# Token stage of a vision tower: squares once per row of cells, another order of work on GpSimd and VectorE

## What was changed

Two neighbouring units share a row of cells (the upper unit's second row is the next unit's first). So far ScalarE squared both rows of each unit and GpSimd added both. Now each row is squared once, and its sum stays in one of two buffers, chosen by `(a + b) % 2`; four half units are left of six in a pair. GpSimd forms the roots of the tile behind ahead of the slot's square sums. VectorE finishes the tile behind (`t1`) at the start of a slot, then forms waves or cell sums, then the normed tile (`t2`), then waits for the current tile and takes its statistics (`t0`); before, the parts of `t0`, `t1` and `t2` were interleaved between common drains, with waves and cell sums in front of them.

```diff
@@ scalar
-            def squares(u, b, loads, a, used=None):
+            def squares(u, b, loads, a, half, used=None):
...
-                act.wait_ge(sq_free, 2 * u + a + 1)
+                act.wait_ge(sq_free, half + 1)
...
-                    nc.scalar.activation(sqs[:, a], src[:, 0:NA], ACT.Square)
+                    nc.scalar.activation(sqs[:, (a + b) % 2], src[:, 0:NA], ACT.Square)
...
-                        if pos < 3 and not begin:
-                            u, b, loads = UNIT_AT[(pos + 1) // 2]
-                            squares(3 * r + u, b, 16 * r + loads, (pos + 1) % 2, 2 * r + 1 if b < 2 else None)
-                        if pos in (4, 5):
-                            u, b, loads = UNIT_AT[2]
-                            squares(3 * r + u, b, 16 * r + loads, pos % 2, 2 * r + 2)
-                        if pos == 6:
-                            squares(3 * r + 4, 2, 16 * r + 32, 0)
+                    if pos < 2 and not (isinstance(r, int) and r == 0):
+                        squares(3 * r + 1, 2, 16 * r + 16, pos, 4 * r + 2 + pos)
+                    if not (isinstance(r, int) and r == 3):
+                        if pos == 3:
+                            squares(3 * r + 2, 1, 16 * r + 16, 1, 4 * r + 4, 2 * r + 1)
+                        if pos == 5:
+                            squares(3 * r + 3, 0, 16 * r + 32, 1, 4 * r + 5, 2 * r + 2)
@@ gpsimd
             def slot(at):
+                if (tile := at(1)):
+                    older = back(tile[0], tile[1], (3, 3, 3, 7, 4, 4, 4)[tile[1]])
+                    if older:
+                        pool.wait_ge(xh_set, number(older) + 1)
+                    roots(number(tile), tile[1] % 4)
                 if (tile := at(0)):
...
-                    elif pos < 6:
-                        u, b, _ = UNIT_AT[pos // 2]
-
-                        pool.wait_ge(tok_mm, 7 * r + (0, 0, 3)[pos // 2])
-                        add_squares(3 * r + u, b, pos % 2)
+                    elif pos in (0, 2):
+                        pool.wait_ge(tok_mm, 7 * r - 3)
+                        add_squares(2, pos // 2, 4 * r + 2 + pos // 2)
+                    elif pos in (3, 6) and not (isinstance(r, int) and r == 3):
+                        add_squares(1 if pos == 3 else 0, 1, 4 * r + 4 + pos // 6)
                     root(number(tile), pos % 4)
-                if (tile := at(1)):
-                    roots(number(tile), tile[1] % 4)
@@ vector
             def cell_sums(b, loads, u, done):
...
-                dve.wait_ge(sq_half, 2 * u + 2)
+                dve.wait_ge(sq_half, u)
...
             def slot(at):
...
+                if t1:
+                    dve.drain()
...
+                    v.scalar_tensor_tensor(h1, s1b[:], s1[:, 6:7], cb[:], ALU.mult, ALU.add)
+                    dve.drain()
+                    v.scalar_tensor_tensor(h1, s2b[:], s1[:, 7:8], h1, ALU.mult, ALU.add)
...
+                        last = v.scalar_tensor_tensor(h1, pp[:, 1, 0:D], s1[:, 4:5], h1, ALU.mult, ALU.subtract if minus else ALU.add)
+                        if minus:
+                            last.then_inc(m2_free, 1)
...
+                    v.bn_stats(bn1[:], h1)
+                    dve.drain()
+                    v.bn_aggr(s1[:, 8:10], bn1[:]).then_inc(hvar_set, 1)
...
+                if t0:
...
+                        waves(3 * r + u, b)
+                    elif pos in (3, 6):
+                        if pos == 3:
+                            cell_sums(1, 16 * r + 16, 4 * r + 5, 7 * r + 2)
+                        else:
+                            cell_sums(0, 16 * r + 32, 4 * r + 6, 7 * r + 6)
+                if t0 and isinstance(r, int) and (r, pos) == (0, 2):
+                    weights_apart()
                 if t2:
...
+                    dve.drain()
                     v.tensor_tensor(h2, h2, x, ALU.add).then_inc(bs_set, 1)
...
                 if t0:
                     dve.wait_ge(tok_mm, number(t0) + 1)
...
@@ tensor
-                        mm(out[:, 0:NA], w[:, a], sqs[:, a], start=(a == 0), stop=False, skip_group_check=True)
+                        mm(out[:, 0:NA], w[:, a], sqs[:, (a + b) % 2], start=(a == 0), stop=False, skip_group_check=True)
```

More of the change, by code:

```diff
@@ L1342, in _ @@
             act.wait_ge(rs_set, 1)
-            squares(0, 0, 16, 0)
-            squares(0, 0, 16, 1)
-            squares(1, 2, 16, 0)
+            squares(0, 0, 16, 0, 0)
+            squares(0, 0, 16, 1, 1)
+            squares(1, 2, 16, 0, 2)
             def slot(at):
@@ L1351, in slot @@
                     if begin:
-                        squares(1, 2, 16, 1)
+                        squares(1, 2, 16, 1, 3)
                     if pos in (0, 4):
                         stats(2 * r + pos // 4)
[L1355 to L1358, removed]
-                        if pos < 3 and not begin:
-                            u, b, loads = UNIT_AT[(pos + 1) // 2]
-                            squares(3 * r + u, b, 16 * r + loads, (pos + 1) % 2, 2 * r + 1 if b < 2 else None)
-                        if pos in (4, 5):
-                            u, b, loads = UNIT_AT[2]
-                            squares(3 * r + u, b, 16 * r + loads, pos % 2, 2 * r + 2)
-                        if pos == 6:
-                            squares(3 * r + 4, 2, 16 * r + 32, 0)
+                    if pos < 2 and not (isinstance(r, int) and r == 0):
[5 more added lines that the diff above has]
+                            squares(3 * r + 3, 0, 16 * r + 32, 1, 4 * r + 5, 2 * r + 2)
                 if (tile := at(2)) and not is_last(tile):
@@ L1386, in _, with add_squares @@
             nc.gpsimd.memset(rs[:], 0.0).then_inc(rs_set, 1)
-            def add_squares(u, b, a):
-                pool.wait_ge(sq_half, 2 * u + a + 1)
+            def add_squares(b, a, half):
+                pool.wait_ge(sq_half, half + 1)
                 if b < 2:
-                    dst = sqs[:, a]
+                    dst = sqs[:, (a + b) % 2]
                     src = [dst] + [sqt[:, c * NA:(c + 1) * NA] for c in range(KC - 1)]
@@ L1430, in _ @@
             add_squares(0, 0, 0)
-            add_squares(0, 0, 1)
+            add_squares(0, 1, 1)
             def slot(at):
+                if (tile := at(1)):
[3 more added lines that the diff above has]
+                    roots(number(tile), tile[1] % 4)
                 if (tile := at(0)):
                     r, pos = tile
[L1436 to L1443, removed]
-                    elif pos < 6:
-                        u, b, _ = UNIT_AT[pos // 2]
-                        pool.wait_ge(tok_mm, 7 * r + (0, 0, 3)[pos // 2])
-                        add_squares(3 * r + u, b, pos % 2)
+                    if isinstance(r, int) and r == 0:
+                        for b, a, half in {0: ((2, 0, 2), (2, 1, 3)), 3: ((1, 1, 4),), 6: ((0, 1, 5),)}.get(pos, ()):
+                            add_squares(b, a, half)
+                    elif pos in (0, 2):
[3 more added lines that the diff above has]
+                        add_squares(1 if pos == 3 else 0, 1, 4 * r + 4 + pos // 6)
                     root(number(tile), pos % 4)
-                if (tile := at(1)):
-                    roots(number(tile), tile[1] % 4)
             tiles(pool, slot, 1, lambda: None)
@@ L1517, in slot @@
                     r, pos = t0
[L1518 to L1531, removed]
                     st, y = st1[:, pos % 4], pe1[:, pos % 4]
@@ L1542, in slot @@
                     v.tensor_tensor(s1[:, 4:6], s1[:, 12:14], const[:, C_SIX:C_SIX + 2], ALU.mult)
+                if t1:
+                    dve.drain()
+                    each = 32 if STEPS[t1[1]] > 1 else 16
+                    stored = (1 if t1[1] == 3 else 2) * each * t1[0] + (each if t1[1] >= 4 else 0)
+                    if not (isinstance(stored, int) and stored == 0):
+                        dve.wait_ge(bs_st[k1], stored)
+                    v.scalar_tensor_tensor(h1, s1b[:], s1[:, 6:7], cb[:], ALU.mult, ALU.add)
+                    dve.drain()
+                    v.scalar_tensor_tensor(h1, s2b[:], s1[:, 7:8], h1, ALU.mult, ALU.add)
+                    minus = is_shared(t1) and t1[1] % 4 == 1
+                    if is_shared(t1):
+                        dve.drain()
[3 more added lines that the diff above has]
+                    dve.drain()
+                    v.scalar_tensor_tensor(h1, y1[:, 0:D], s1[:, 4:5], h1, ALU.mult, ALU.subtract if minus else ALU.add)
+                    dve.drain()
+                    v.scalar_tensor_tensor(h1, y1[:, 256:256 + D], s1[:, 5:6], h1, ALU.mult, ALU.add).then_inc(tok_free, 1)
+                    dve.drain()
+                    v.bn_stats(bn1[:], h1)
+                    dve.drain()
+                    v.bn_aggr(s1[:, 8:10], bn1[:]).then_inc(hvar_set, 1)
+                    if isinstance(t1[0], int) and t1 == (3, 3):
+                        wins.set_ones_row(dve)
@@ new lines, in slot @@
+                if t0:
+                    if isinstance(r, int) and r == 3:
```

(20 more changed lines are left out.)

## The computation

```python
out5 = _patch_shift(x, SHIFT)
waves = _haar_detail_mean(out5)
tok = _layernorm(_patchify(out5, P), ln1_g, ln1_b) @ w1 + b1
wtok = _layernorm(_patchify(waves, P // 2), ln2_g, ln2_b) @ w2 + b2
return tok + wtok
```

## Where the time went without the edit

| what | value |
|---|---|
| median of 3 runs | 1101.72 us (1098.81 to 1102.09) |
| profiled execution: its own time / span | 1101.25 / 1099.2 us |
| PE busy | 963.2 us (88%) |
| DVE busy | 657.0 us (60%) |
| ACT busy | 514.4 us (47%) |
| POOL busy | 535.5 us (49%) |
| mean granted clock of TensorE | 0.93 |
| 216 to 303 us, one row pair (87.00 us) | PE 79.20, DVE 62.63, ACT 29.88, POOL 63.70 us busy |

### Its profile

One profiled execution on the slowest core, in us unless ns is written; L12 is line 12 of the kernel. 1 busy time (PEld: TensorE's weight loads), 2 busy tenths in 40 slices (PEclk: granted clock), 3 DMA queues, 4 the chain that ended last, 5 costly groups with the idle time before them and its releaser, 6 DMA issues.

```text
span 1099.2 us, 24139 instructions
## 1 busy us (share of the span) xinstructions
PE 963.2 (88%) x6876; PEld 831.7 (76%) x6877; DVE 657.0 (60%) x1719; ACT 514.4 (47%) x1324; POOL 535.5 (49%) x1034
## 2 busy tenths in 40 slices
PE   7977799899899789958999999999389999999960
PEld 5776798887889556537888888887389999999950
DVE  7477758758754588875688888886522222222216
ACT  1232233332420445453577777776345555554424
POOL 1667758758752133242246666665634444444430
PEclk9988898999989989979999999998589999999985
DMA  9556327437110060020360000000211111111118
GB/s 373 217 216 259 132 113 292 162 131 289 64 44 8 19 113 4 0 41 13 146 239 20 17 22 17 22 17 23 65 31 43 43 39 39 39 43 43 43 42 261
DMA packets 41781, 102.89 MB, mean 94 GB/s; under 512 B 7382, under 2 KB 28736, under 8 KB 38917
## 3 DMA queue, kind: packets, MB, share of 16 engines
q1 hardware_dynamic: 29941, 88.67, 23.2%
q0 software_dynamic: 5760, 9.68, 2.6%
q10 hardware_dynamic: 6032, 3.96, 1.2%
HBM read 86.11 MB, written 18.32 MB: 95 GB/s over the span
## 4 chain that ended last, share of the span: by engine, by line
PE 35%; issue 21%; POOLq 18%; DVE 7%; POOL 6%; DMA 3%; DVEq 2%; ACT 2%; SPq 1%; ACTq 0%
POOLq L571 6%; PE pp L924 5%; PE pe L904 3%; POOLq L1400 2%; PE pe L191 2%; PE pe L192 2%; PE pp L971 2%; PE pp L943 2%; PE pe L951 2%; POOLq L1418 2%; POOLq L561 2%; DMA x<-yy_d 2%; PE pe L1721 1%; POOL st L1426 1%; PE pp L220 1%
## 5 line engine op out<-in xcount | busy, mean ns | idle before, releaser
L869 ACT ACTIVATE hT<-pe,eb 128x128 f32<-128x128 f32 x336 | 100.0, 381 | 128.1 <-PE pe L998 128.1
L1011 PE MATMUL pp<-w2s,hT 128*128 x672 | 120.3, 329 | 0.3
L1011 PEld LDWEIGHTS pp<-w2s,hT 128*128 128x128 f32 x672 | 107.8, 190 | 4.2 <-issue 3.6
L773 DVE TENSOR_TENSOR ys<-pp,b2s 128x192 f32<-128x192 f32 x56 | 20.0, 357 | 124.5 <-PE pp L1011 122.6
L995 PE MATMUL pe<-xsT,ew 128*128 128x128 f32 x672 | 85.6, 278 | 2.3 <-ACT xsT L857 2.3
L995 PEld LDWEIGHTS pe<-xsT,ew 128*128 128x128 f32 x672 | 83.4, 194 | 2.9 <-ACT xsT L857 2.9
L567 POOL DMA_INDIRECT yy_d<-ys,yix x56 | 57.2, 1022 | 46.5 <-issue 46.5
L546 POOL DMA_INDIRECT xs_d<-xsrc,dst x64 | 66.2, 1035 | 25.7 <-issue 25.1
L1721 PE MATMUL pe<-wm,xm 128*128 128x193 f32 x432 | 72.6, 327 | 0.4 <-issue 0.4
L1721 PEld LDWEIGHTS pe<-wm,xm 128*128 128x128 f32 x432 | 70.6, 189 | 1.3 <-issue 1.3
L1401 POOL TENSOR_TENSOR sqs<-sqs,sqt 128x448 f32<-128x448 f32 x56 | 67.4, 1203 | 8.0
(11 more groups left out here) (281 smaller groups left out, 2438.1 us busy)
## 6 DMA issues: line engine op xcount, KB each, us to landing
xm<-in_xm SPq DMA_DIRECT2D x7, 2688.0 KB, 14.0
raw<-in_xwa SPq DMA_DIRECT2D x7, 1792.0 KB, 7.1
raw<-in_xwb SPq DMA_DIRECT2D x7, 1536.0 KB, 10.5
x<-in_x SPq DMA_DIRECT2D x4, 1536.0 KB, 10.6
xs<-xs_d SPq DMA_DIRECT2D x56, 96.5 KB
x<-yy_d SPq DMA_DIRECT2D x8, 672.0 KB
w1s<-in_W SPq DMA_DIRECT2D x1, 4608.0 KB, 14.5
w2s<-in_W SPq DMA_DIRECT2D x1, 4608.0 KB, 25.2
```

The costliest lines, as they stand in the source:

```text
L869: last = f(self.hT[:, u, c], pe1[:, 2 * u + c % 2, (c // 2) * ROWS:(c // 2 + 1) * ROWS], ACT.Gelu, bias=self.b1[:, u, c:c + 1])
L1011: last = mm(pp[:, u, 0:D], self.hT[:, u, n], self.w2s[:, bass.ds(e, 1), n * D:(n + 1) * D].rearrange("p o d -> p (o d)"), start=(n == 0), ...
```

## Forecast, written ahead of the run

TensorE was taken to bound the token stage. Gains of 19 us at the accumulator gaps, 3 at the middle gaps and 1 at the start, less 1 for drains, took 1101.7 us to about 1080 us, range 1069 to 1092 us.

## Measured

New time over old: 1.0046, so close to no change.

The kernel with the change takes 1106.31 us, the median of 10 runs (1103.99 to 1108.47); the kernel before takes 1101.48 us on the same chips (10 runs). The ratio is 1.0046, with a 95% interval of 1.0035 to 1.0057: slower by about 5 us. The profiled execution after took 1106.64 us, with a span of 1104.8 us.

What follows compares the result with a forecast made beforehand.

Steps and rivals of the forecast that it cites:

- TensorE sets the end of the token stage: Token stage, about 89 to 348 us: TensorE idles only in short gaps; 24 matmuls behind one take 5.75 to 7.04, not 4.20 us.
- The three gaps of 5.65, 5.15 and 5.36 us at the shared accumulator go: TensorE's waits for VectorE's pass freeing the accumulator: with slower groups they cost 23 us, of which some 19 come back.
- may end half a microsecond late: GpSimd's square sums, starting after the roots: this possible lateness is why some 19 of 23 us come back.
- The middle gaps give back 3 us: Gaps ahead of a pair's middle group: two cost about 3 us each, and perhaps half comes back, 3 us.
- The first gap, 9.10 us, stays: Token stage's first gap: VectorE still has waves, weight differences, finish and cell sums in a row; 1 us from the start.
- VectorE's order brings the gain: VectorE's finish ahead of cell sums should free the accumulator before TensorE asks; some 19 of 23 us come back.
- The strongest way to the other side: VectorE's finish, waves and cell sums run serially; cell sums some 3 us late at seven group starts, about 1108 us; slower: 0.05.

## Afterwards

### Why the prediction was wrong

The forecast was 1080 us (1069 to 1092); measured were 1106.31 us against 1101.48 us before.

The main cause of the outcome is the order on GpSimd. The change puts the roots of the tile behind ahead of a slot's square sums, and the sums are what TensorE wants next. With this order alone put back, the kernel took 1079.33 us, 22 us less than the kernel before: roots in front cost 27 us and turn the rest of the change, which is a gain, into a loss of 5 us.

Where the forecast's terms went is seen at the first product behind each group's square sums, after against before (102.53 against 99.21 us in the first group, 317.30 against 313.64 us in the last). The groups at the ends of the pairs gave back 2.8, 0 and 1.2 us, 4 us where the forecast had 19: a new stop, with a slow group behind it, took most of what the old one had cost. The middle groups lost 2.1 and 2.2 us, where it had a gain of 3. Up to the first group 3.3 us were lost, where it had a gain of 1.

Point by point:

- **TensorE sets the end of the token stage, and a gap costs its length and a slow group behind it.** Right. After the change 24 matmuls take 4.16 to 4.20 us where no gap stands ahead of them, and four that take 1.69 us take 3.20 us behind a gap of 4 us. Not every short gap has its slow group: behind gaps of 1.05 and 2.17 us, in two of the kernels run later, 24 matmuls took 4.18 us. Between 216 and 303 us of the span TensorE is busy 78.92 of 87 us after the change, at a mean granted clock of 0.92; with the one order on GpSimd put back it is busy 85.46 us with the full clock (1.00) granted, the 2.4 GHz level.
- **The three gaps of 5.65, 5.15 and 5.36 us at the shared accumulator go, since the tile's finish now comes first.** Right: none of the three is left. The reason given was only part of it: with VectorE's new order alone, gaps of 4.7 to 5.2 us stood at the same three places, now at the cell sums; with each row squared once alone, gaps of 2.7 to 3.2 us were left at the accumulator.
- **The square sums "may end half a microsecond late".** This is the step that failed. They ended 4.09, 4.08 and 3.99 us late at the ends of the pairs and 2.11 and 1.55 us late in the middle. The forecast let the roots go first at next to no cost: it counted neither their wait for VectorE nor what wide VectorE instructions beside them do to their length. The runs showed both: GpSimd stood idle for 3.6 us, with the squares ready, until VectorE had finished the tile; then the roots ran beside the cell sums and took 5.6 us; then came 6.2 us of sums. With the cell sums cut to a twelfth the roots took 2.7 us and the lateness fell to about 1 us; with the square sums cut to one addition of five, and the order kept, the kernel took 1082.32 us.
- **The middle gaps give back 3 us.** Wrong in sign: 0.58 us of idle time became 2.57 + 1.55 us. At position 2 the roots run beside the waves and take 6.6 us instead of 2.7 (from start to start), the square sum behind them is late, and the tile's root is behind that sum, so VectorE's finish and cell sums are late too.
- **The first gap, 9.10 us, stays.** Nearly: it is 7.82 us, with 3.26 us ahead of the transposes before it and 2.11 us at the square sums behind it, where the kernel before had none, so the first group's 1 us of gain became a loss of a few us.
- **VectorE's order brings the gain.** Only half seen. Alone, on the kernel before, it took 1105.98 us, a loss of 5 us: with six square sums per pair the root of a tile comes late (behind a sum, at 302.07 us), and the cell sums now wait behind the finish. Squaring each row once alone took 1085.72 us, a gain of 15 us; VectorE's order on top of it gained 6 us more (1079.33 us). The forecast gave the fewer square sums no term of their own, and they were the larger part.
- **The strongest way to the other side, 1108 us.** The time was near, the mechanism not: the cell sums were named as what would come late at all seven group starts. They were 2.5 us late at the middle groups of the second and third pair and on time at the ends of the pairs; the square sums were the main wait. What this rival describes is what VectorE's order did alone, on the kernel before: the cell sums were 4.7 to 5.2 us late at five groups, and the time was 1105.98 us. That both times lie near 1108 us is chance.
- The forecast sum of 1080 us was thus the time of the change without its GpSimd part, 1079.33 us. That is partly luck, as it had the parts in the wrong proportion.

The price of the roots stood in the trace of the kernel before, where they ran beside the cell sums too, and where VectorE waited for them ahead of its finish. Timeline ahead of the gap that ends at 302.52 us:

```profile
294.99 0.19 POOL L1415 TENSOR_TENSOR st<-st,const 128x1 f32<-128x1 f32 x1
295.20 1.76 DVE L1509 TENSOR_TENSOR sm<-xm 128x1536 f32<-128x1536 f32 x1 [0.45 <-issue]
295.32 2.04 POOL L1417 TENSOR_TENSOR st<-st,const 128x1 f32<-128x1 f32 x1
...
299.66 0.54 POOL L1426 TENSOR_TENSOR st<-st,const 128x1 f32<-128x1 f32 x1
```

The six instructions took 300.20 - 294.99 = 5.2 us here. Started at the end of the finish (298.0 us in the kernel after) and followed by 6.2 us of sums, they end at 309.4 us; TensorE asks for the sums at 306.06 us.

That the wait only moves with every order, the rival of this explanation, held in two of the kernels (VectorE's order alone, and the sums put first at positions 3 and 6 alone) and not in the decisive one. It is a matter of where the square sums fall. Right behind the tile's root (at positions 3 and 6 alone) they ran beside VectorE's finish, stretched two of its instructions from 0.42 to 1.2 and 1.3 us, and the kernel took 1092.79 us. Behind the root and the older tile's roots they missed the finish, and the kernel took 1079.33 us.

Not settled: some 2 us of the 5.6 us in span were lost behind the token stage (the first matmul of the windows came 3.3 us later, the output projection of that stage 4.5 us, the end 5.6 us), and with the order put back the kernel was 26 us ahead of the kernel before at that first matmul and 21 us ahead at the end. No run asked why.

### What to carry to other kernels

On an engine that runs its work in order, ask of each item who wants it next and when its inputs are ready: a short item that waits for another engine costs everything behind it, and here a chain of roots put in front moved 6 us of ready work 4 us past its deadline. A short chain of tiny instructions on GpSimd isn't short beside wide VectorE instructions that read two SBUF operands; take its length from a row with that neighbour. And less work on an engine is not the same as earlier work: GpSimd had 37 us less to do and delivered later.

### What the runs showed of the hardware

VectorE and GpSimd hold each other up instruction by instruction. The first two of GpSimd's 128x1 instructions for the roots took 0.20 and 0.64 us with no wide VectorE instruction beside them, and 1.74 and 2.04 us beside VectorE's 1.76 us additions; VectorE's 128x192 instruction with two SBUF tensors took 0.42 us alone and 1.32 us beside GpSimd's additions, while the one behind it that reads PSUM kept its 0.42 us. The normed tile (128x192, one tensor input, in SBUF) was held up as well: 0.38 us alone, 1.19 us beside the additions. VectorE's cell sum took 2.53 us instead of 1.76 beside GpSimd's additions, which in turn took 7.6 us for four instead of 4.9.

The Trainium skill says in "SBUF — State Buffer", section "SBUF: two separate sides", that the two engines share one pair of SBUF ports as an exclusive lock, held for the whole instruction, and that a VectorE instruction takes part when it has two SBUF inputs (against a GpSimd instruction that reads SBUF) or runs in a mode that uses two ports. These rows agree with the first: a tiny instruction lasts about as long as the wide one beside it (2.04 against 1.76 us), and the instruction with a PSUM operand isn't held up. Whether the normed tile, with its one input, ran in such a mode no run shows. The Trainium skill also says in "Perfetto Trace Analysis", section "GPSIMD Engine Instruction", that durations of GpSimd are best taken from start to start; the 5.6 and 2.7 us above are taken so.
